# A causal-attention block: one 128-row mask product, values' products cut smaller, transposes in two steps

**Profile.** The page is one execution under the profiler, slowest core; times in us unless marked ns, Lnnn a source line. Parts: engine busy times, 40 slices in busy tenths (PEclk is TensorE's granted clock), DMA queues, the critical chain, the costliest instruction groups (busy, mean ns, idle before and its releaser), DMA issues.

```text
span 587.1 us, 9550 instructions
## 1 busy us (share of the span) xinstructions
PE 508.2 (87%) x3512; PEld 352.7 (60%) x3512; DVE 348.0 (59%) x634; ACT 245.9 (42%) x367; POOL 184.4 (31%) x359
## 2 busy tenths in 40 slices
PE   1499999888988989888898888979787999999996
PEld 1488887455544544444444444443477897888885
DVE  4997323766476766767677676740579818354120
ACT  1344431054355554546555455565662333122120
POOL 0422200021122222222222221221384756557351
PEclk9989997555898987979889798895997999999999
DMA  8735453012121221212212122310200001010101
GB/s 235 182 131 193 161 181 104 2 32 62 32 57 37 63 61 34 63 32 63 56 39 63 38 56 62 118 29 1 92 0 2 0 1 42 1 40 1 42 0 41
DMA packets 20676, 35.95 MB, mean 61 GB/s; under 512 B 4399, under 2 KB 11635, under 8 KB 20630
## 3 DMA queue, kind: packets, MB, share of 16 engines
q1 hardware_dynamic: 18756, 33.20, 18.8%
q0 software_dynamic: 304, 1.33, 0.9%
q10 hardware_dynamic: 1570, 0.80, 0.6%
HBM read 23.10 MB, written 11.80 MB: 59 GB/s over the span
## 4 chain that ended last, share of the span: by engine, by line
PE 77%; DVE 12%; issue 5%; ACT 2%; DMA 1%; ACTq 1%; POOL 0%; POOLq 0%; DVEq 0%
PE ps L908 20%; PE ps L983 17%; PE ps L1031 14%; PE ps L1134 10%; DVE mneg L763 7%; PE ps L985 4%; PE ps L990 4%; PE ps L903 2%; PE ps L1041 1%; DMA c_t<-in_cond 1%; PE ps L887 1%; PE ps L1062 1%; PE ps L877 1%; PE ps L1135 1%; DVE xn L631 1%
## 5 line engine op out<-in xcount | busy, mean ns | idle before, releaser
L763 DVE TENSOR_REDUCE mneg<-ps 128x1 f32<-128x1024 f32 (+7 forms) x256 | 185.1, 751 | 98.9 <-PE ps L985 98.8
L530 ACT ACTIVATE pt<-ps 128x512 f32<-128x512 f32 (+1 forms) x192 | 149.5, 809 | 161.0 <-PE ps L990 160.8
L983 PE MATMUL ps<-k_st,q_st 54*128 54x512 f32 (+3 forms) x384 | 148.3, 454 | 36.9 <-DVE mneg L763 24.6
L412 POOL TENSOR_SCALAR_AFFINE_SELECT pt<-pt 128x128 f32<-128x128 f32 x256 | 69.4, 295 | 269.0 <-ACT pt L530 269.0
L983 PEld LDWEIGHTS ps<-k_st,q_st 54*128 54x128 f32 x384 | 73.1, 219 | 103.9 <-DVE mneg L763 83.7
L990 PE MATMUL ps<-q_st,k_st 56*128 56x512 f32 (+3 forms) x384 | 124.3, 436 | 3.5 <-ACT pt L530 3.5
L1031 PE MATMUL ps<-pt,v_sb 128*19 128x512 f32 (+3 forms) x768 | 86.9, 557 | 1.5 <-DVE ctx_sb L752 1.5
L985 PE MATMUL ps<-half_mask,half_id 64*128 64x128 bf16 x512 | 81.5, 246 | 0.0
L990 PEld LDWEIGHTS ps<-q_st,k_st 56*128 56x128 f32 x384 | 70.3, 218 | 13.9 <-ACT pt L530 9.2
L576 ACT ACTIVATE hs<-ps 128x512 f32<-128x512 f32 x36 | 21.6, 599 | 80.4 <-PE ps L908 74.1
L439 POOL TENSOR_TENSOR h_l<-hs,h_h 128x512 fp32r<-128x512 f32 x36 | 47.4, 1326 | 20.9 <-DVE h_h L842 20.9
(11 more groups left out here) (126 smaller groups left out, 730.1 us busy)
## 6 DMA issues: line engine op xcount, KB each, us to landing
q_st<-qk_scratch SPq DMA_DIRECT2D x96, 72.0 KB
k_st<-qk_scratch SPq DMA_DIRECT2D x96, 72.0 KB
qk_scratch<-qk_st SPq DMA_DIRECT2D x12, 512.0 KB, 2.8
x_sb<-in_x SPq DMA_DIRECT2D x4, 576.0 KB, 6.5
out<-x_sb SPq DMA_DIRECT2D x4, 576.0 KB, 3.0
qk_scratch<-qk_st SPq DMA_DIRECT2D x4, 384.0 KB, 3.3
wa_sb<-in_L_cond_Wa POOLq DMA_DIRECT2D x1, 1296.0 KB, 8.8
raw<-in_L_cond_W SPq DMA_DIRECT2D x1, 1296.0 KB
```

The costliest lines, as they stand in the source:

```text
L412: last = nc.gpsimd.affine_select(out=block, in_=block, compare_op=ALU.is_ge, fill=0.0, base=0, pattern=[[1, P]], channel_multiplier=-1)
L530: nc.scalar.activation(part_of(h, i)[:, at:at + GW[g]], slot_of(g)[:, 0:GW[g]], ACT.Exp, scale=SCALE).then_inc(exp_done, 1)
L763: nc.vector.tensor_reduce(mneg[:, n % 3, i:i + 1], src, axis=AX.X, op=ALU.max, negate=True).then_inc(max_used, 1)
L983: return mm(slot[:, c0:c1], stack(q_st, b)[0:SR, i * P:(i + 1) * P], stack(k_st, b)[0:SR, c0:c1], start=True, stop=c1 < (i + 1) * P)
```

**Timings so far.**

| what | before |
|---|---|
| median of three runs | 591.32 us (588.56 to 591.33) |
| the profiled execution | 588.82 us, span 587.1 us |
| PE busy | 508.2 us (87%), 3512 matmuls |
| DVE busy | 348.0 us (59%) |
| ACT busy | 245.9 us (42%) |
| POOL busy | 184.4 us (31%) |
| chain of waits, by engine | PE 77%, DVE 12%, issue 5%, ACT 2% |
| row maxima on DVE (L763), 256 instructions | 185.1 us busy, 98.9 us idle before them, on PE's mask products |
| values' products (L1031), 768 | 86.9 us busy, 557 ns mean |
| mask products (L985), 512 of 64 rows | 81.5 us busy, 246 ns mean |
| granted TensorE clock, 300 to 320 us | 1.00 |
| granted TensorE clock, mean of the span | 0.894 |

**Reference program.**

```python
mod = silu(c) @ Wa + ba
sh_msa, sc_msa, g_msa, sh_mlp, sc_mlp, g_mlp = jnp.split(mod, 6, axis=1)
x = x + g_msa[:, None, :] * attn(modulate(ln(x), sh_msa, sc_msa))
x = x + g_mlp[:, None, :] * mlp(modulate(ln(x), sh_mlp, sc_mlp))

def attn(x):
    q, k, v = (x @ W, reshaped to b h t d, for W in (Wq, Wk, Wv))
    scores = einsum('bhqd,bhkd->bhqk', q, k) / sqrt(18)
    scores = where(triu(ones, k=1), -inf, scores)
    w = softmax(scores, axis=-1)
    ctx = einsum('bhqk,bhkd->bhqd', w, v)
    return ctx @ Wp + bp
```

**Patch.** The mask is added to the diagonal block by one product over 128 rows (bf16 identity times bf16 mask) in place of two over 64 rows, and the half-size copies of the two matrices, their eight DMA transfers and the wait for them go. The values' products of a set are cut at other columns and put into other steps. The table below gives the columns of values' products per step; the sum is 4608 in both.

| period | before: step 1, 3, 5, 7 | after: step 1, 3, 5, 7 |
|---|---|---|
| 0 | 0, 512, 512, 0 | 0, 384, 256, 384 |
| 1 | 512, 512, 512, 0 | 512, 256, 256, 256 |
| 2 | 512, 512, 0, 0 | 512, 256, 256, 256 |
| 3 | 512, 512, 0, 0 | 768, 256, 0, 0 |

The eight transposes of period 3 are split: four in step 5, four in step 7. ScalarE's copy of a set's result comes after the third group of exponentials of a head and not after the fourth, and VectorE's division one step earlier.

```diff
-    VALUES_AT = [{3: [(0, 0, CHUNK)], 5: [(0, CHUNK, L)]},
-                 {1: [(4, CHUNK, L)], 3: [(3, 3 * P, CHUNK), (5, 5 * P, L)], 5: [(3, CHUNK, L)]},
-                 {1: [(1, CHUNK, L)], 3: [(1, P, CHUNK), (7, 7 * P, L)]},
-                 {1: [(2, CHUNK, L)], 3: [(2, 2 * P, CHUNK), (6, 6 * P, L)]}]
-    OUT_COPY_AT, TURN_AT, NORM_AT = 3, 7, 1
+    VALUES_AT = [{3: [(0, 0, 3 * P)], 5: [(0, 3 * P, CHUNK), (0, CHUNK, 5 * P)], 7: [(0, 5 * P, L)]},
+                 {1: [(4, CHUNK, L)], 3: [(3, 3 * P, CHUNK), (3, CHUNK, 5 * P)], 5: [(3, 5 * P, 7 * P)],
+                  7: [(3, 7 * P, L), (5, 5 * P, 6 * P)]},
+                 {1: [(5, 6 * P, L), (1, CHUNK, 6 * P)], 3: [(1, 6 * P, L)], 5: [(1, P, 3 * P)],
+                  7: [(1, 3 * P, CHUNK), (7, 7 * P, L)]},
+                 {1: [(2, CHUNK, L), (2, 2 * P, CHUNK)], 3: [(6, 6 * P, L)]}]
+    PART_OF_TILE = [0, 2, 3, 1, 1, 1, 3, 2]
+    LAST_OF_PART = [(0, 5 * P), (5, 6 * P), (7, 7 * P), (6, 6 * P)]
+    OUT_COPY_AT, TURN_AT, NORM_AT = 2, (5, 7), 0
...
             def score_pieces(i):
-                cuts = [(c0, min(c0 + CHUNK, (i + 1) * P), None) for c0 in range(0, (i + 1) * P, CHUNK)]
-                return cuts + [(i * P, (i + 1) * P, e) for e in range(2)]
+                cuts = [(c0, min(c0 + CHUNK, (i + 1) * P), False) for c0 in range(0, (i + 1) * P, CHUNK)]
+                return cuts + [(i * P, (i + 1) * P, True)]
...
-            def score_piece(n, slot, i, c0, c1, e):
+            def score_piece(n, slot, i, c0, c1, masking):
+                if masking:
+                    return mm(slot[:, c0:c1], ident_b[:], mask[:], start=False, stop=True)
                 b = n % STACKS
-                if e is None:
-                    return mm(slot[:, c0:c1], stack(q_st, b)[0:SR, i * P:(i + 1) * P], stack(k_st, b)[0:SR, c0:c1],
-                              start=True, stop=c1 < (i + 1) * P)
-                return mm(slot[:, c0:c1], half(half_id, b, e), half(half_mask, b, e), start=False, stop=e == 1)
+                return mm(slot[:, c0:c1], stack(q_st, b)[0:SR, i * P:(i + 1) * P], stack(k_st, b)[0:SR, c0:c1],
+                          start=True, stop=c1 < (i + 1) * P)
...
-            def weighted_values(m, i, s):
-                if i == 0 and s == min(VALUES_AT[i]):
+            def weighted_values(m, period, s):
+                if period == 0 and s == min(VALUES_AT[0]):
                     pe.wait_ge(ctx_ready, m)
...
-                for kt, q0, q1 in VALUES_AT[i][s]:
+                for kt, q0, q1 in VALUES_AT[period][s]:
+                    i = PART_OF_TILE[kt]
                     for r in range(4):
...
-                                  start=i == 0, stop=i == 3, skip_group_check=True)
-                if s == max(VALUES_AT[i]):
-                    last.then_inc(pv_done, 1)
+                                  start=kt == 0 and q0 % CHUNK == 0, stop=(kt, q0) == LAST_OF_PART[3], skip_group_check=True)
+                    if (kt, q0) == LAST_OF_PART[i]:
+                        last.then_inc(pv_done, 1)

-            def turned_back(m):
+            def turned_back(m, s):
                 pe.wait_ge(out_copied, m + 1)
-                for i in range(TQ):
+                for i in range(0, TQ // 2) if s == TURN_AT[0] else range(TQ // 2, TQ):
                     last = nc.tensor.transpose(out_t_ps[:, i * P:(i + 1) * P], out_t[:, i * P:(i + 1) * P], ident[:])
-                last.then_inc(turned, 1)
+                if s == TURN_AT[1]:
+                    last.then_inc(turned, 1)
```

More of the change, by code:

```diff
@@ L126, in conditioned_transformer_block @@
     mask = place("mask", [P, P], bf16)
-    half_id = place("half_id", [P, 2, P], bf16)
-    half_mask = place("half_mask", [P, 2, P], bf16)
     wp_h = place("wp_h", [P, FULL, D], f32r)
@@ L213, in conditioned_transformer_block @@
         qk_out = [sem(f"qk_out{m}") for m in range(5)]
-        halves_in = sem("halves_in")
         stacks_in = [sem(f"stacks_in{b}") for b in range(STACKS)]
@@ L257, in stack @@
             return tensor[64 * (b // 2):64 * (b // 2) + SM, b % 2, :]
-        def half(tensor, b, e):
-            return tensor[64 * (b // 2):64 * (b // 2) + 64, e, :]
         def part_of(h, i):
@@ L463, in _ @@
             nc.scalar.activation(sc_t[0:KC, :, :], c_t[0:KC, :, :], ACT.Silu).then_inc(silu_c, 1)
[L465 to L469, removed]
             def round_weight(loaded, value, hi_done, dst_h, dst_r, src, n, rows):
@@ L1019, in scores @@
                             last.then_inc(st_ready, 1)
-            def weighted_values(m, i, s):
-                if i == 0 and s == min(VALUES_AT[i]):
+            def weighted_values(m, period, s):
+                if period == 0 and s == min(VALUES_AT[0]):
                     pe.wait_ge(ctx_ready, m)
-                last_group = max(g for g in range(NG) for kt, q0, q1 in VALUES_AT[i][s]
+                last_group = max(g for g in range(NG) for kt, q0, q1 in VALUES_AT[period][s]
                                  for k, a, b in GROUPS[g] if k == kt and a < q1 and q0 < b)
                 pe.wait_ge(masked, NG * (4 * m + 3) + last_group + 1)
-                for kt, q0, q1 in VALUES_AT[i][s]:
+                for kt, q0, q1 in VALUES_AT[period][s]:
+                    i = PART_OF_TILE[kt]
                     for r in range(4):
@@ L1071, in pe_head @@
                             weighted_values(m, i, s)
-                        if i == 3 and s == TURN_AT:
-                            turned_back(m)
-            pe.wait_ge(halves_in, 8 * 16)
+                        if i == 3 and s in TURN_AT:
+                            turned_back(m, s)
             for n in range(HEADS + SET_LAG):
```

**Outcome.** Run time went up by 12.1%.

| | before | after |
|---|---|---|
| median | 590.73 us (4 runs, 588.56 to 591.33) | 662.02 us (4 runs, 657.32 to 681.66) |
| ratio to before | | 1.1211, 95% interval 1.1168 to 1.1254 |
| profiled execution, span | 588.82 us, 587.1 us | 659.93 us, 658.2 us |
| mean granted clock | 0.894 | 0.82 |
| time at 1.2 GHz: 2 x (1 - clock) x span | 124 us | 237 us |

The change made the kernel 12% slower.

What follows compares the result with a forecast made beforehand. The bound was the loop through the wide score slot: TensorE writes and masks a block, VectorE reduces it, then the next is written. Gains 6 + 9 + 3 - 4 = 14 us gave 577 us, range 564 to 592.

Steps and rivals of the forecast that it cites:

- the transposes and the copy: Period 3's eight transposes, split into halves mostly behind reduces, with the earlier copy: 0.7 us a set, 6 us gained.
- 9 from the clock: Around periods 3 and 0, most stretches at 1.2 GHz go: about 1.2 us a set, 9 us gained.
- 3 from the mask: Four masks a head on the score loop: one product saves 7 us at most, 3 counted after waiting for both halves.
- less 4 for steps made fuller: 768 columns in step 1 of period 3, 384 in step 7 of period 0: 0.5 us a set, 4 us lost.
- Filling the gaps to keep the clock up: Values' products of 256 to 384 columns in nearly all steps where TensorE waited fit behind reduces; most slow stretches go.
- The rival that was named: Eight more half-to-full-height switches a head, 0.1 us each, four on the loop: 13 us, giving 598 us; slower: 0.12.

**Why the prediction was wrong.**

The kernel became 12% slower, 662.02 us, where 577 us was forecast with a range of 564 to 592: 6 us from the transposes and the copy, 9 from the clock, 3 from the mask, less 4 for steps made fuller. The main cause is the mask as one product over 128 rows: with the 64-row mask products put back and all the rest of the change kept, the kernel took 600.46 us, and with the one-product mask as the only change it took 694.43 us, against 589.13 us for the kernel before on the same chip. A period below is the time of one head, counted 0 to 3 within a set of four heads; the transposes stand in period 3 and VectorE's division in period 0.

**The term that failed: the mask as a gain of 3 us.** The forecast saw that a full-height product must wait until both halves of the array are free, but took the price to be smaller than the 0.06 us of the product that is saved. The traces show otherwise. All around the mask TensorE runs two streams side by side, scores of one head in one half of its rows, transposed scores of another in the other half. A product over all rows starts only when both have come to an end, and both start again behind it. From the last 512 columns of scores to the next block's first it took 0.33 us before and 0.48 us after, at 2.4 GHz: 0.15 us more for one mask product than for two. With the one-product mask as the only change it is 0.15 to 0.19 us in steps 0, 2 and 4 of a head, nothing in step 1, where a full-height transpose follows, and a head at 2.4 GHz takes 8.64 us in place of 7.79, 27 us over 32 heads. What is paid for is the height of a product that stands between half-height ones, not its columns or the number of products:

- one more full-height product per block that streams a single zero column, with both old mask products kept, gave 695.82 us against 591.16;
- the same single column over 64 rows gave 601.24 us against 591.16;
- one 64-row product in place of two gave 581.49 us against 589.13;
- the full-height mask in step 1 alone, right ahead of a transpose that is full-height in any case, gave 588.88 us against 591.16, no loss.

Not separated is whether TensorE empties itself at each change of height or whether a full-height product, with its weight load, only has to find both halves free; the times above are in keeping with either.

The Trainium skill says in "TensorEngine Tiling (Array Packing)", Key Properties, that changing the tiling mode, and not just the tile, drains TensorE. The two runs with one column agree with it: 105 us when the added product is over 128 rows, 10 us when it stays at 64.

**The clock: a gain of 9 us was forecast, a loss came.** The time at 1.2 GHz went from 124 to 237 us. Before, a slow stretch between 165 and 390 us ended after 3 to 10 us; after, TensorE stayed at 1.2 GHz from 278 to 310 us and from 380 to 400 us, though shown busy for 31.50 of 32 and 20.00 of 20 us. A period 2 entirely in such a stretch took 14.37 us (402.67 to 417.04), one at 2.4 GHz 9.02 us, so an estimate from these two is that each microsecond at 1.2 GHz costs 0.37: 113 us more of them make about 42 of the 71 us. The remainder, near 29 us or 0.9 us a head, is of the size that heads at 2.4 GHz show, 9.02 us against 7.79 in period 2. The kernel with the mask alone bears the estimate out: 202 us more at 1.2 GHz make 75 us, 0.85 us a head makes 27, together 102 of the 103 us between the two traced spans. The split is worked out all the same; no run held the clock fixed. That the mask brings the slow stretches is shown: with the mask alone there were 326 us at 1.2 GHz, with the single full-height column 336, with the single half-height column 153. Why the clock does not rise while TensorE is shown busy stays open; the busy time counts pipelined products whole, so gaps between their starts do not show in it. The Trainium skill, "TensorE: Matmul & The Clock Gate", What's actually happening, has it that the halved clock is the default state and activity releases it. The profile's busy share does not tell when that happens in this trace: it is 20.00 in 20 us at 1.2 GHz.

**The transposes and the copy: a gain of 6 us was forecast.** Mechanism and size hold: with the 64-row masks and the new schedule, period 3 took 8.65 us at 2.4 GHz, before 9.27 us at the same clock: 0.62 us a set, net of what the fuller step 1 of this period costs, where 0.7 was forecast. The 4 us counted against the gain for fuller steps were not measured by themselves. The gain did not reach the total. In the trace of that kernel period 0 rose from 9.51 to 11.83 us, for the clock fell there and stayed low for some ten microseconds. That trace is of an execution of 605.00 us; ten of them lie between 590.77 and 612.45 us, with granted clocks of 0.894 down to 0.853, and in none did the schedule gain anything on the 589.13 us of before.

**Filling the gaps to keep the clock up.** The forecast had products of the values with the exponentials in nearly all steps in which TensorE waits, and expected most of the slow stretches to go. With the new schedule and the 64-row masks no slow stretch began in period 3 any more, where five of eight had before. But the forecast passed over step 1 of period 0, which stays without any such products, and where VectorE's division stands too: TensorE was busy for 2.24 of the 4 us before the clock fell, and it fell in period 0 of each of the six sets between 165 and 390 us. The total at 1.2 GHz was 159 us in that trace, against 124 before. Under the one-product mask the even schedule did help: 662.02 us with it and 694.43 us without, 237 against 326 us at 1.2 GHz.

**The rival that was named** had the right mechanism, a cost for each switch from half-height to full-height products. It charged 0.1 us on four blocks a head, 13 us, and let the clock be as before: 598 us. Measured were 0.85 us a head with the mask alone, 27 us, and on top of that the clock, which makes most of the difference to 662 us. The chance of 0.12 given to a slower kernel was too low: in the kernel before, two 64-row masks and the full-height values' products behind them took 0.21 us from start to start, while two such masks follow each other in 0.07 us. That leaves 0.14 us for the step to full height, more than the 0.06 us of the product saved.

**What to carry to other kernels.**

Where two products run side by side in the two halves of TensorE's rows, keep everything between them at that height, even at twice the number of products: a single full-height product there cost 0.15 us net of the product it saved, and 256 of them cost 62 us in one schedule and 105 us in the other, by the estimate above the larger part of it through the clock. Put full-height work next to other full-height work, as with the mask ahead of the transpose. Judge a merge of products by the start-to-start times of their neighbours and by the idle time with the releaser "issue" (ahead of the mask's weight loads: 22.8 us in the kernel before, 82.8 us in the changed one), not by the busy time of the merged products, which went down from 81.5 to 66.2 us.

**What the runs showed of the hardware that was not expected.**

A full-height product of one column, added between half-height ones, gave 695.82 us; one of 128 columns in place of two half-height ones gave 694.43 us. TensorE can be shown busy for 20.00 of 20 us and still be granted 1.2 GHz throughout. And a small loss of time between products can multiply: 0.85 us a head is 27 us over 32 heads at 2.4 GHz, but the kernel with the mask alone lost 105 us, with 326 us at 1.2 GHz in place of 124.
